# Token scale's root taken last, q and k parts sent one by one, gate bias added on VectorE, tap sums alternating with additions to h

## What was changed

The token normalisation no longer uses the scale: the tokens are multiplied by norm_w alone, and their layer norm gets an epsilon that carries the mean square, so that the result is the same. The scale itself is applied when h is kept, tile by tile. The root of the scale is taken after the last exponentials. The first two q and k blocks are saved part by part, and each part is placed when its own save has landed. The copy of v goes from VectorE to ScalarE. The addition of the normalised xn to h goes from VectorE to GpSimd. The gate's bias is added by VectorE as the scores are read. Tap sums alternate with the additions to h.

```diff
@@ SyncE
-                for n in range(4):
+                for g in range(2):
+                    sp.wait_ge(placed[g].sem, placed[g].at(b, 0))
+                    alone(sp)
+                for t in range(SHIFT):
+                    save_part(b, 0, t)
+                save_part(b, 1, 0)
+                place_part(b, 0, 0)
+                save_part(b, 1, 1)
+                place_part(b, 0, 1)
+                save_part(b, 1, 2)
+                place_part(b, 1, 0)
+                place_part(b, 0, 2)
+                place_part(b, 1, 1)
+                place_part(b, 1, 2)
+                for n in range(2, 4):
...
-                    if n == 1:
-                        for r in range(2):
-                            sp.wait_ge(parts_out[r].sem, parts_out[r].at(b, 16))
-                        place_quad(b, 0)
...
+            def save_part(b, n, t):
+
+                made = (part_high, part_mid, part_low)[t]
+                sp.wait_ge(made.sem, made.at(b, n + 1))
+                alone(sp)
+                sp.dma_start(qk_dram[n, t], parts[:, n, t, :]).then_inc(part_out[n][t].sem, 16)
+
+            def place_part(b, r, t):
+
+                sp.wait_ge(part_out[r][t].sem, part_out[r][t].at(b, 16))
+                alone(sp)
+                for m, part in enumerate((Q_PARTS, K_PARTS)[r]):
+                    if part == t:
+                        src = qk_dram[r, t].rearrange("(q j d) s -> q d j s", q=2, j=4)[0]
+                        sp.dma_start(stack[0][r][DH * m:DH * (m + 1), :, :], src).then_inc(placed[0].sem, 16)
@@ GpSimd
+                pool.wait_ge(ln_norm.sem, ln_norm.at(b, 2 * NT))
+                nc.gpsimd.tensor_tensor(h[:, :, :], h[:, :, :], xn[:, :, :], ALU.add).then_inc(xn_added.sem, 1)
@@ ScalarE
-                        nc.scalar.activation(h[:, :, :].rearrange("p i n -> p (i n)"),
-                                             next_h.rearrange("p i n -> p (i n)"), ACT.Copy).then_inc(h_kept.sem, 1)
+                        act.wait_ge(tok_rec.sem, tok_rec.at(b, 1))
+                        alone(act)
+                        for i in range(NT):
+                            last = nc.scalar.activation(h[:, i, :], next_h[:, i, :], ACT.Copy,
+                                                        scale=tok_scale[:, i:i + 1])
+                        last.then_inc(h_kept.sem, 1)
...
+                act.wait_ge(v_mm.sem, v_mm.at(b, 1))
+                act.wait_ge(att_set.sem, att_set.at(b, 1))
+                nc.scalar.activation(
+                    v_ext[:, :, 0:HEADS * (DH + 1)].rearrange("p i (h d) -> p i h d", h=HEADS)[:, :, :, 0:DH],
+                    ps[:, 0:4, :].rearrange("p k (r h d) -> p (k r) h d", r=2, h=HEADS),
+                    ACT.Copy).then_inc(v_ready.sem, 1)
...
-                            if k == ROOT_AT:
-                                token_root(b + 1)
...
-                for p in range(NT // 2):
-                    norm_root(b + 1, 0, p)
+                token_deviation(b + 1)
...
+            def token_deviation(b):
+
+                for p in range(NT // 2):
+                    tiles = slice(2 * p, 2 * p + 2)
+                    act.wait_ge(ln_stats.sem, ln_stats.at(b, p + 1))
+                    root(deviation[:, tiles], mv[:, tiles, 1], 1.0, both_eps, ln_dev)
                 root(tok_rms[:, :], square_sum[:, :], 1.0 / D, rms_eps, tok_root)
@@ TensorE
-                            last = mm(ps[:, 4, i * NE:(i + 1) * NE], ones_row[:, :], gate_b[:, :],
-                                      start=False, stop=True)
@@ VectorE, scale_tokens
-                dve.wait_ge(tok_root.sem, tok_root.at(b, 1))
-                nc.vector.reciprocal(tok_scale[:, :], tok_rms[:, :]).then_inc(tok_rec.sem, 1)
-                dve.wait_ge(tok_rec.sem, tok_rec.at(b, 1))
+                dve.drain()
                 for i in range(NT):
-                    nc.vector.scalar_tensor_tensor(next_h[:, i, :], raw(i), tok_scale[:, i:i + 1], norm_w[:, :],
-                                                   ALU.mult, ALU.mult)
+                    tt(next_h[:, i, :], raw(i), norm_w[:, :], ALU.mult)
...
+                dve.drain()
+                dve.wait_ge(tok_sq.sem, tok_sq.at(b, NT))
+                for p in range(NT // 2):
+                    pair = slice(2 * p, 2 * p + 2)
+                    nc.vector.scalar_tensor_tensor(mv[:, pair, 1], square_sum[:, pair], LN_EPS / D, mv[:, pair, 1],
+                                                   ALU.mult, ALU.add).then_inc(ln_stats.sem, 1)
@@ VectorE, after the tokens' normalisation and in the loop
+                dve.wait_ge(tok_root.sem, tok_root.at(b, 1))
+                nc.vector.reciprocal(tok_scale[:, :], tok_rms[:, :]).then_inc(tok_rec.sem, 1)
...
-                all_xn = xn[:, :, :].rearrange("p i n -> p (i n)")
-                dve.drain()
-                tt(all_h, all_h, all_xn, ALU.add)
...
-                nc.vector.tensor_copy(scores4[:, :, :], ps[:, 4, 0:NT * NE].rearrange("p (i e) -> p i e", e=NE))
+                tt(scores4[:, :, :], ps[:, 4, 0:NT * NE].rearrange("p (i e) -> p i e", e=NE),
+                   gate_b[:, :].unsqueeze(1).to_broadcast([P, NT, NE]), ALU.add)
...
-                sum_taps(b + 1)
                 for p in range(NT // 2):
+                    sum_taps(b + 1, MINIMAL[p])
                     dve.wait_ge(wo_mm.sem, wo_mm.at(b, p + 1))
                     tt(all_h[:, p * HALF:(p + 1) * HALF], all_h[:, p * HALF:(p + 1) * HALF], ps[:, p, :],
                        ALU.add).then_inc(h_ready.sem, 1)
```

More of the change, by code:

```diff
@@ L169 @@
 SQUARES = {1: (0, 1), 2: (2, 3), 3: (4,), 4: (5,), 5: (6,), 6: (7,)}
-ROOT_AT = 6
 SCALE_AT = 8
-VALUES = 8
 FIRST = [("raw", 0, k) for k in range(RAW)] + [("rows", 0, 0)] + [("raw", 1, k) for k in range(EARLY)]
@@ L201, in build @@
         mask_cols = sb("mask_cols", [P, P], BF16)
-        ones_row = sb("ones_row", [1, P])
         ones_bf = sb("ones_bf", [BIAS_ROWS, P], BF16)
@@ L207, in build @@
         rms_eps = sb("rms_eps", [P, 1])
+        both_eps = sb("both_eps", [P, 1])
         ln_eps = sb("ln_eps", [P, 1])
@@ L223, in build @@
         gate_w = sb("gate_w", [P, DC, NE])
-        gate_b = sb("gate_b", [1, NE])
+        gate_b = sb("gate_b", [P, NE])
         bias = sb("bias", [BIAS_ROWS, 2 * NE + 1, D], BF16)
@@ L491, in build @@
         be_mm = signal("be_mm", NT // 2)
+        xn_added = signal("xn_added", 1)
         be_added = signal("be_added", NT // 2)
@@ L518, in build @@
         part_low = signal("part_low", 4)
-        parts_out = [signal(f"parts_out{n}", 16, start=1) for n in range(4)]
+        part_out = [[signal(f"part_out{n}{t}", 16, start=1) for t in range(SHIFT)] for n in range(2)]
+        parts_out = {n: signal(f"parts_out{n}", 16, start=1) for n in (2, 3)}
         v_ready = signal("v_ready", 1)
@@ L551, in build @@
             (pick_state, a["c_pick_state"].bitcast(BF16)), (out_w, a["out_w"]), (out_w_turned, a["out_w_turned"]),
-            (gate_w, a["gate_w"]), (gate_b, a["gate_b"]), (g1, a["g1"]), (be1, a["be1"]),
+            (gate_w, a["gate_w"]), (gate_b, a["gate_b"].partition_broadcast(P)), (g1, a["g1"]), (be1, a["be1"]),
             (g2, a["g2"].partition_broadcast(P)), (be2, a["be2"]), (w_o, a["w_o"]),
@@ L723, in _ @@
             for s in (scan_ready, read_out, y_added, drive_pooled, h_ready, early_w_in,
-                      qk_turned, *parts_out, *placed):
+                      qk_turned, *part_out[0], *part_out[1], *parts_out.values(), *placed):
                 pool.sem_inc(s.sem, s.start)
@@ L728, in _ @@
             pool.memset(xT[:, :, S + 1:S + 2], 0.0).then_inc(preset.sem, 1)
-            pool.memset(ones_row[:, :], 1.0).then_inc(preset.sem, 1)
+            pool.memset(top[:, :], 0.0).then_inc(preset.sem, 1)
             pool.memset(ones_bf[:, :], 1.0).then_inc(preset.sem, 1)
@@ L732, in _ @@
             pool.memset(rms_eps[:, :], RMS_EPS).then_inc(preset.sem, 1)
+            pool.memset(both_eps[:, :], LN_EPS * RMS_EPS)
             pool.memset(ln_eps[:, :], LN_EPS).then_inc(preset.sem, 1)
@@ L820, in _ @@
                     if n >= 2:
-                        pool.wait_ge(parts_out[n - 2].sem, parts_out[n - 2].at(b, 16))
+                        pool.wait_ge(part_out[n - 2][2].sem, part_out[n - 2][2].at(b, 16))
                     nc.gpsimd.tensor_tensor(parts[:, n % 2, 2, :], plain[:, n % 2, :], parts[:, n % 2, 1, :],
@@ L905, in square_tokens @@
                                      accum_out=square_sum[:, i:i + 1]).then_inc(tok_sq.sem, 1)
-            def token_root(b):
-                act.wait_ge(tok_sq.sem, tok_sq.at(b, NT))
-                alone(act)
+            def token_deviation(b):
[3 more added lines that the diff above has]
+                    root(deviation[:, tiles], mv[:, tiles, 1], 1.0, both_eps, ln_dev)
                 root(tok_rms[:, :], square_sum[:, :], 1.0 / D, rms_eps, tok_root)
@@ L914, in _ @@
                 square_tokens(0, i, squares[:, i, :], xn[:, i, :])
-            token_root(0)
```

(37 more changed lines are left out.)

## The computation

```python
x = x * lax.rsqrt(jnp.mean(x * x, axis=-1, keepdims=True) + RMS_EPS) * norm_w   # end of the token embedding
...
h = _L0_tok_ref(x, ...)
h = h + _L0_attn_ref(_layernorm(h), ...)   # convolution of three taps, selective scan, 512 x 16 states
h = h + _L0_ffn_ref(_layernorm(h), ...)    # gate (top 2 of 4 experts), two products with layer norms
h = h + _L1_attn_ref(_layernorm(h), ...)   # 16 heads of 16, rotation, causal softmax
h = h + _L1_ffn_ref(_layernorm(h), ...)    # one of 8 weight matrices for each token, chosen by its position
```

## The kernel as it stood

| | |
|---|---|
| median of 3 runs | 5310.65 us (5308.01 to 5314.05) |
| the profiled execution | 5305.8 us, span 5304.1 us |
| TensorE (PE) busy | 4404.3 us, 83% |
| VectorE (DVE) busy | 3954.0 us, 75% |
| ScalarE (ACT) busy | 2201.4 us, 42% |
| GpSimd (POOL) busy | 2275.2 us, 43% |
| chain that ended last | PE 38%, DVE 25%, issue 19%, POOL 5%, ACT 5%, DMA 4% |
| mean granted TensorE clock | 0.857 of full speed |

### Its profile

One profiled execution on the slowest core, in us unless ns is written; L12 is line 12 of the kernel. 1 busy time (PEld: TensorE's weight loads), 2 busy tenths in 40 slices (PEclk: granted clock), 3 DMA queues, 4 the chain that ended last, 5 costly groups with the idle time before them and its releaser, 6 DMA issues.

```text
span 5304.1 us, 70467 instructions
## 1 busy us (share of the span) xinstructions
PE 4404.3 (83%) x20850; PEld 1990.5 (38%) x20867; DVE 3954.0 (75%) x6729; ACT 2201.4 (42%) x2891; POOL 2275.2 (43%) x1517
## 2 busy tenths in 40 slices
PE   6888888788978888787887878878898788887985
PEld 3316342263413534154341633316333163422633
DVE  5797758877598775977669776797667977588774
ACT  1442355424453244532545325452254423554233
POOL 1593117731186312952139421493115931177311
PEclk7879898798977999788997889879898798987988
DMA  5340414413143312423134231441413403144131
GB/s 204 134 168 35 75 65 154 161 37 76 67 162 130 76 38 91 169 99 76 37 109 171 78 76 38 144 169 55 78 61 134 169 35 75 65 154 161 35 78 68
DMA packets 188484, 531.28 MB, mean 100 GB/s; under 512 B 23119, under 2 KB 67507, under 8 KB 180595
## 3 DMA queue, kind: packets, MB, share of 16 engines
q1 hardware_dynamic: 179658, 502.16, 30.3%
q0 software_dynamic: 8368, 23.73, 1.4%
HBM read 457.91 MB, written 67.11 MB: 99 GB/s over the span
## 4 chain that ended last, share of the span: by engine, by line
PE 38%; DVE 25%; issue 19%; POOL 5%; ACT 5%; DMA 4%; DVEq 3%; SPq 1%; POOLq 0%; ACTq 0%
DVE buf_scan L1864 6%; DVE part_max L2001 5%; PE ps L1505 5%; PE ps L1446 4%; PE ps L1487 3%; POOL buf_scan L792 2%; PE ps L1350 2%; PE ps L1414 2%; PE ps L1176 2%; PE ps L1372 2%; PE ps L1244 2%; DVE buf_du L1888 2%; PE ps L1198 2%; PE ps L1264 2%; PE ps L1289 2%
## 5 line engine op out<-in xcount | busy, mean ns | idle before, releaser
L792 POOL TENSOR_TENSOR buf_scan<-buf_scan,buf_decay 128x1024 f32<-128x1024 f32 x512 | 1195.5, 2356 | 153.8 <-DVE buf_scan L1864 153.8
L2001 DVE TENSOR_REDUCE part_max<-ps 128x1 f32<-128x512 f32 (+3 forms) x1216 | 730.8, 655 | 246.1 <-PE ps L1449 174.0
L1077 ACT ACTIVATE buf_decay<-ps 128x1024 f32<-128x1024 f32 (+2 forms) x640 | 594.2, 938 | 678.1 <-PE ps L1487 675.3
L993 ACT ACTIVATE ps<-buf_delta,neg_a 128x1024 f32<-128x1024 f32 x512 | 572.5, 1118 | 678.4 <-DVE buf_scan L1864 674.8
L1264 PE MATMUL ps<-buf_scan,ident 64*64 64x512 f32 x4096 | 756.9, 822 | 34.5 <-POOL buf_scan L792 32.9
L835 POOL TENSOR_SCALAR_AFFINE_SELECT buf_decay<-buf_decay 128x256 f32<-128x256 f32 (+1 forms) x384 | 186.9, 490 | 1251.9 <-ACT buf_decay L1077 1250.5
L1254 PE MATMUL ps<-w_v,pick_state 96*128 96x512 bf16 x1024 | 415.7, 498 | 332.5 <-DVE xT L1845 174.2
L1864 DVE TENSOR_TENSOR_SCAN buf_scan<-ps,xT 128x1024 f32<-128x1024 f32 x256 | 580.5, 2277 | 25.2 <-ACT ps L993 25.2
L1864 DVE TENSOR_TENSOR_SCAN buf_scan<-ps,xn 128x1024 f32<-128x1024 f32 x256 | 581.0, 2277 | 16.6 <-ACT ps L993 16.2
L1254 PEld LDWEIGHTS ps<-w_v,pick_state 96*128 96x128 bf16 x1024 | 68.5, 104 | 924.7 <-DVE xn L1845 372.5
L801 POOL TENSOR_TENSOR buf_du<-buf_du,g 128x512 f32<-128x512 f32 x128 | 162.0, 1266 | 508.1 <-DVE buf_du L1888 508.1
(11 more groups left out here) (266 smaller groups left out, 7387.1 us busy)
## 6 DMA issues: line engine op xcount, KB each, us to landing
buf_decay<-c_rows_dram SPq DMA_DIRECT2D x512, 512.0 KB, 3.8
qk_parts<-buf_delta SPq DMA_DIRECT2D x32, 768.0 KB, 4.9
buf_u<-qk_parts SPq DMA_DIRECT2D x192, 128.0 KB, 5.9
buf_decay<-sorted_h_dram SPq DMA_DIRECT2D x27, 640.0 KB, 5.8
sorted_out_dram<-buf_scan SPq DMA_DIRECT2D x27, 640.0 KB, 3.3
w_stream<-in_w_moe SPq DMA_DIRECT2D x8, 2048.0 KB, 9.6
w_stream<-w_sorted SPq DMA_DIRECT2D x8, 2048.0 KB, 7.6
buf_y<-in_c_trig SPq DMA_DIRECT2D x8, 2048.0 KB, 9.0
```

The source lines that it names most:

```text
L792: nc.gpsimd.tensor_tensor(scan[:, k % RING, :], scan[:, k % RING, :], c_rows[:, k % RING, :], ALU.mult).then_inc(read_out.sem, 1)
L993: nc.scalar.activation(decay[decay_slot(k)], delta[:, c, :], ACT.Exp, scale=neg_a[:, n, c:c + 1]).then_inc(decay_ready.sem, 1)
L1077: nc.scalar.activation(probs_view(n % PROBS, cols, heads), heads_view(2 + 2 * (n % SLOTS), cols, heads), ACT.Exp, scale=float(DH) ** -0.5) ...
L2001: nc.vector.tensor_reduce(part_max[:, i, s0 // HALF, heads[0]:heads[-1] + 1], raw_view(bank, cols, heads), AX_X, ALU.max)\
```

## Timing with the edit

New time over old: 0.9702, so faster.

The changed kernel takes 5150.07 us (median of 4 runs, 5148.36 to 5150.66) against 5309.33 us for the kernel before: a ratio of 0.9702, with a 95% interval from 0.9686 to 0.9719.

A forecast was written before the change was run, and what follows sets the result against it. No single engine was taken to bound the kernel: at each touched joint one engine waits for another. Five terms sum to 12.5 us a batch, 100 us in eight, 5310 to 5210 us; range 5178 to 5250.

The forecast's parts named there:

- Root out of the exponentials: Last quad of attention: moving the token scale's root to the end removes two table loads and the root, 2.3 us a batch.
- Wait for the q and k parts: Start of attention: saving the first two blocks part by part removes nearly all of TensorE's 4.79 us wait, 4.0 us.
- Gate bias: At the gate: eight pairs of bias matmuls, each delaying the next scores by 0.31 us, go; 2.5 us a batch.
- Copy of v to ScalarE: First maxima of attention: the copy leaves VectorE's unbroken row for idle ScalarE, 2.3 us a batch.
- Earlier scatter: Tap sums: alternating them with the h additions starts the scatter sooner and ends VectorE's wait for sorted rows, 1.4 us.
- Addition of xn to h moved to GpSimd: Expert stage: the addition was hidden behind the first expert product on VectorE, so moving it gains nothing.
- The feared way to a slower kernel: First quad: split transfers queue one behind the other, bringing it some 18 us later, about 5350 us; slower given 0.03.

## Looking back

### Why the forecast had the sign and the places, and was 59 us short

The main cause of the measured gain: four holds at the joints between stages went (two waits of TensorE, the gate's extra matmuls, and a copy in VectorE's unbroken row), and with the two waits the half-speed matmuls that came behind them. With the four steps behind them undone together (the root between the exponentials, the gate's bias by matmuls, the first q and k blocks saved whole, the copy of v on VectorE) the kernel took 5294.1 us, so these four are worth 144 of the 159 us. Put back one at a time, they gave back 4.6, 4.1, 6.3 and 2.2 us a batch in their own stretches, 17.2 us together; 144 us are 18.0 us a batch.

The forecast summed five terms to 12.5 us a batch, 100 us; the traces show 18.4 us a batch. The largest miss is read from these rows of the last quad in the second batch, first in the kernel before, then in the changed one:

```profile
1359.18 1.03 PE L1487 MATMUL ps<-buf_u 99*128 99x512 bf16 x2 [3.75 <-ACT buf_decay L1077]
...
1360.14 1.94 PE L1505 MATMUL ps<-buf_decay,buf_du 128*32 128x512 f32 x8
...
1363.39 2.99 ACT L1077 ACTIVATE buf_decay<-ps 128x1024 f32<-128x1024 f32 x3 [1.95 <-PE ps L1487]
```

```profile
1318.70 0.60 PE L1522 MATMUL ps<-buf_u 99*128 99x512 bf16 x2 [0.40 <-ACT buf_decay L1117]
...
1319.24 1.07 PE L1540 MATMUL ps<-buf_decay,buf_du 128*32 128x512 f32 x8
...
1321.36 2.99 ACT L1117 ACTIVATE buf_decay<-ps 128x1024 f32<-128x1024 f32 x3 [0.40 <-PE ps L1522]
```

Term by term:

- **Root out of the exponentials, put at 2.3 us: wrong, it is 5.1 us in the trace and 4.6 us with the root put back alone.** This is the largest miss. The forecast took the two table loads of 1.28 us and the root, 2.9 us in all, and then deducted a wait for scores. Nothing was to be deducted: averaged over the batches, the exponential behind the root ended 3.2 us earlier after the change, counted from the quads' first score. And a second part was missing. While ScalarE loaded its tables, TensorE stood idle for 3.75 us in the second batch of the kernel before, and right behind that its granted clock was 0.57 of full over 4 us, that is, mostly at the level of 1.2 GHz: eight value products took 1.94 us, which take 1.07 us in the changed kernel at a clock of 1.00. ScalarE then waited 1.95 us for the next scores. From there on the last quad was 5.1 us behind instead of 3.2, on the mean of the batches. The lower clock stands behind the stall in all eight batches before the change, and in none after it. With the root in the middle again and 14 extra matmuls for TensorE during the stall, the clock stayed at 1.00, and the kernel took 5173.2 us instead of 5194.2 us. The Trainium skill (ScalarE: Activation LUTs, section What ACT_TABLE_LOAD costs) puts a table load at about 1283 ns, and the trace agrees with 1.28 us. The Trainium skill (TensorE: Matmul & The Clock Gate, section HAM oscillation — how this bites in real kernels) tells of a matmul kernel whose waits for data between bursts bring the clock back to its lower level each time; the four kernels compared here agree, with 0.57 (before the change) and 0.66 (root put back) behind the stall, and 1.00 where there was no such stall (the changed kernel) or it was filled.
- **Wait for the q and k parts, put at 4.0 us: mis-sized, it is 5.9 us.** The mechanism held: saved part by part, the last third lands before the values' projection ends. But the row of 4.79 us was one batch, and a discount was taken from it. The group of these matmuls on the page before had 46.0 us of idle time put down to the transfer, 5.75 us a batch. With the blocks saved whole again the wait was 5.65 us in the second batch and the kernel took 5216.7 us. Behind the wait the first four matmuls took 0.61 us at a granted clock of 0.50, both there and before the change; they take 0.39 us at 1.00 after it.
- **Gate bias, put at 2.5 us: mis-sized, it is 4.0 us.** The forecast took the 0.31 us by which a pair of bias matmuls held the next scores back. A tile took 0.85 us with the pair and takes 0.44 us without (eight tiles in 3.49 us), so the pair cost 0.41 us, 3.3 us in eight. Near the end of the scores a tile took 1.46 us, at a granted clock of 0.50; over the eight tiles that adds 1.4 us (8.22 us from the first gate matmul to the next transposes, mean of the batches, for 8 times 0.85). Of these 4.7 us, some 0.7 are lost again in the rest of the expert stage, where 12.3 instead of 10.4 us behind the scores now fall at the lower clock: the stage as a whole, up to the q and k projections, is 4.05 us shorter. With the bias matmuls back the kernel took 5181.9 us, 4.0 us a batch more.
- **Copy of v to ScalarE, put at 2.3 us: right**, 2.2 us for the stretch of the first maxima with the copy back on VectorE. Between the two traces that stretch lost 2.7 us; 0.5 of them go with the wait for the parts, and came back with it.
- **Earlier scatter, put at 1.4 us: right in size**, 1.38 us to the sorted rows' statistics; nothing of it was lost on the way to the first routed product (13.17 and 13.11 us). Not tested by itself; with the four other steps undone this stretch still takes 14.82 us, but a batch is only 0.65 us shorter than before the change (640.52 for 641.17), and the kernel is 9 us under the one before (5303.2 us in the same runs), of which 3.5 us are the program's start.
- **Addition of xn to h moved to GpSimd, put at nothing: right as far as the trace shows.** VectorE waits for TensorE there in both kernels, 2.22 us before and 5.13 us after the change in the second batch. Not tested by itself.
- Not in the forecast: the projections of q and k take 1.1 us a batch more after the change (the 512 matmuls of q and k at 638 ns for 619 ns on the pages). It is the clock: two batches of the changed kernel have 2.8 us at the lower level there and take 37.9 us, as before the change; the other six have 5.5 to 6.2 us and take 39.2 to 39.6 us. It goes away when the gate's bias matmuls come back (38.02 us). And the program's start is 5.1 us shorter, among it the 2.27 us that VectorE waited for the first root.

The range failed for the same reason as the sum: every term was read from the rows of one batch, two of them with a discount, and three of the five were too short. The feared way to a slower kernel, transfers that queue one behind the other, did not happen: the last seven were issued within 3.55 us. The 655 us given for a batch ahead of the change are 641 us by the starts of the tap products; no term used them.

Single steps, put back, cost more than their own stretch: the copy of v, back on VectorE, is worth 2.2 us a batch in its stretch and 43 us in the kernel, 5.4 us a batch. The traces show where the rest went. The same instructions take longer in batches where more of them fall at the lower clock. From the gate scores to the q and k projections the changed kernel takes 87.4 us in the two batches with 7.4 us at it, and 90.3 to 90.4 us in five with 14.3 to 14.6 us; with the copy back all eight batches have 14.5 us and take 90.3 to 90.4 us. In all, 169 us a batch lie at the lower clock in the changed kernel, 177 us with the copy back, 187 us with the four steps undone and 190 us before the change.

What stays open: no run isolated what decides where the lower stretches fall, so the overlap of some 40 us between the single steps is put down to the clock only as an argument. The root, the gate, the parts and the copy, put back singly, change the time at the lower clock by 6.4, -0.6, 10.1 and 8.1 us a batch, 24 us together; put back at once, by 18 us.

### What to carry to other kernels

A wait that stops TensorE is priced twice: its own length, and the matmuls behind it if the granted clock fell, so read the clock of the microseconds after a wait before putting a figure on its removal. Take a wait from the group's idle time over all batches, not from one row. When several such waits are removed together, undo them together as well: the single steps here add up to 186 us, and together they are worth 144 us.

### What the runs showed of the hardware that was not expected

- Work for nothing can shorten a kernel: with the root between the exponentials, 112 extra matmuls (14 a batch, 3.19 us each time) during the stall took 21 us off it, 5194.2 to 5173.2 us, because the granted clock behind the stall was 1.00 instead of 0.66. Without them it fell there in all eight batches, with them in none.
- The clock fell also where TensorE was at work without a gap: in the gate scores, matmuls of 4 columns, the granted clock went from 1.00 to 0.50, and a tile from 0.85 to 1.46 us, within one row of the same instructions.
- Two small float32 matmuls with one row of weights, set between the weight matmuls of the gate, cost 0.41 us a pair at the upper clock, more than the 0.31 us from the pair's start to that of the next weight matmul.
